# A graph-attention and LSTM kernel: the last two edge units share one step, and the last four node blocks are finished with buffers of their own

## The chip, the cores and the metric

The kernel runs on one core of a Trainium2 chip. The metric is the device time of one execution in microseconds. The engines are TensorE (PE, its weight loads PEld), VectorE (DVE), ScalarE (ACT), GpSimd (POOL) and SyncE (SP). Each works through a queue of its own in program order, and they meet only through semaphores.

## What is computed

One layer of graph attention over 3125 nodes of 256 features (four heads of 64) and 53125 edges sorted by destination, then an LSTM with a running sum over the sequence of nodes. Cut to what matters:

```python
h = layernorm(x) @ W                                  # 4 heads of 64
e = leaky_relu(a_src[src] + a_dst[dst], 0.2)
e = exp(e - segment_max(e, dst)[dst])
out = segment_sum(e / segment_sum(e, dst)[dst] * h[src], dst) + bias
x = x + out
# then, on y = layernorm(x)[None]:
gates = y @ W_ih.T + b_ih + b_hh + h_prev @ W_hh.T     # LSTM, 256 wide
x = x + 2 * hs + prefix sums and suffix sums of argmax(logits) * hs
```

## The kernel before

A first stage (to about 75 us) normalises x, writes a table of rows h with the source logit to DRAM and sets up 26 *units*: pieces of 2048 edges (16 tiles of 128) with a window of 128 nodes. The second stage (to about 669 us) aggregates the units; it is where the change lies. The third runs the LSTM over 125 parallel chains, and the fourth forms the running sums and stores the output.

In the second stage every engine runs `step(i)`. In step i unit i is summed: VectorE multiplies the gathered rows of 12 of its 16 tiles by their weights (`messages`, L929, in three parts), ScalarE those of the other four (L588), and TensorE adds them into one PSUM bank with matmuls against a one-hot matrix (`add_up`, L708, four groups of four tiles). `grow_sum` (L941) adds the bank to the running sums of the window in `acc`. In the same step unit i+1 is prepared: its logits are copied out of the gathered rows (`logits`, L875), turned by TensorE, its maxima are formed (`run_maxima`, `split_maxima`, `node_maxima`), and `weights` (L917 to L923) ends in `el`, of which ScalarE makes the weights with Exp (L579, L580). The one-hot of unit i+2 is made (`spread`, L861) and the edges of unit i+3 are loaded. GpSimd gathers the rows of unit i+1 with 16 indirect DMAs (L490). SyncE stores `acc` (`acc_out`, L381), waits until it is stored and loads the next window (`acc_load`, L387); the DRAM array node_acc carries the sums from unit to unit, so the load of a window or of a finished block has to follow the store of the unit before.

With each unit one *block* of 125 nodes counts as finished. Block j (27 of them, with repetitions) goes through these: SyncE's `fin_load` (L399, L400) loads its sums and its x after the store of unit j-1; VectorE's `fin_sum` (L949 to L967, 15 instructions) divides, adds x and computes mean and deviation, and `fin_norm` (L973) writes `y`; TensorE's `fin_turn` (L716) transposes y, ScalarE's `fin_turned` (L593) copies it to `yT`, TensorE's `fin_project` (L725, two halves of four slots, in banks 6 and 7) multiplies by the input weights, and ScalarE's `fin_projected` (L600) puts them into `xproj` with the bias. In a step, fin_sum(i) comes last on VectorE and block i-1 is normalised and projected. The transposed y lies in bank 6 as well, so fin_turn(j) waits until both halves of block j-1 have been read out of their banks.

`steps` (L290) runs step(0), then a hardware loop whose body is six steps (SPAN), four times for this input (units 1 to 24), and then `back`, which sums unit 25 and finishes blocks 24, 25 and 26 one after the other: fin_load(25), fin_sum(25), acc_out(25), fin_load(26), fin_sum(26), and so on. Only one buffer `done_acc` and two `xf` exist.

Of the kernel before, what the change touches and what calls it, by code (L numbers as in the profile page):

```python
# [10 lines left out]
I32 = mybir.dt.int32  # L11
# [36 lines left out]
def build(nc, x, src, dst, gnn_w, att_src, att_dst, gnn_bias, w_ih, w_hh, b_ih, b_hh,  # L48
# [9 lines left out]
    with ctx:  # L58
# [46 lines left out]
        with ExitStack() as c2:  # L105
# [33 lines left out]
            small = sb1("small", [24, 128])  # L139
            pad = sb1("pad", [128, 2, TILES])  # L140
            pad_rows = sb1("pad_rows", [128, MSG])
            stats1 = sb1("stats1", [WIN, XB, 6])
            mean1 = sb1("mean1", [WIN, NW, 2])
            rstd1 = sb1("rstd1", [WIN, NW])
            tmp = sb1("tmp", [WIN, 3, NW])
# [7 lines left out]
            edge_ends = sb1("edge_ends", [1, 2, EU])  # L153
            per_slot = sb1("per_slot", [SL, 2, EU])
# [10 lines left out]
            win_top = sb1("win_top", [SL, NW])  # L165
            win_below = sb1("win_below", [SL, NW])
# [28 lines left out]
            def sem2(name):  # L195
# [16 lines left out]
            done_acc = sb2("done_acc", [WIN, MSG])  # L212
            xf = [sb2(f"xf{q}", [WIN, D]) for q in range(2)]
# [18 lines left out]
            rden = sb2("rden", [WIN, HEADS])  # L232
            stats = sb2("stats2", [WIN, 6])
            meanvar = sb2("meanvar2", [WIN, 2])
            var = sb2("var2", [WIN, 1])
            lnvar = sb2("lnvar", [WIN, 1])
            rstd = sb2("rstd2", [WIN, 1])
            t2 = sb2("t2", [WIN, 1])
# [14 lines left out]
             ident_ready, ohf_ready, cand_ready, vmax_ready, split_step, act_msg_ready) = map(sem2, (  # L253
# [4 lines left out]
                 "vmax_ready", "split_step", "act_msg_ready"))  # L258
            (mx_stored, acc_stored, fin_in, xn_ready, xn_stored, fin_step, var_ready, ln_ready, rstd_ready, norm_step,
             y_ready, yT_psum, yT_ready, proj_psum, proj_done) = map(sem2, (  # L260
                 "mx_stored", "acc_stored", "fin_in", "xn_ready", "xn_stored", "fin_step", "var_ready2", "ln_ready",
                 "rstd_ready", "norm_step", "y_ready", "yT_psum", "yT_ready", "proj_psum", "proj_done"))
            (wt_psum, wt_copied, wmag_ready, wrow_ready, wrow_psum, wtop1_ready, wtop_psum, wscale_step, w16_ready, ln_loaded) = map(sem2, (
                "wt_psum", "wt_copied", "wmag_ready", "wrow_ready", "wrow_psum", "wtop1_ready", "wtop_psum", "wscale_step",
                "w16_ready", "ln_loaded"))
# [10 lines left out]
            yT_p = bank[6][:, 0:2 * WIN].rearrange("p (a n) -> p a n", a=2)  # L276
            proj_p = [bank[6 + j][:, 0:4 * WIN].rearrange("p (s n) -> p s n", s=4) for j in range(2)]
# [12 lines left out]
            def steps(eng, step, back):  # L290
# [15 lines left out]
            def _(sp):  # L306
# [82 lines left out]
                def fin_load(u, m):  # L389
# [8 lines left out]
                    first = unit(sp, 2, u, NW - 1) * WIN  # L398
                    sp.dma_start(done_acc[:, :], node_acc[bass.ds(first, WIN), :]).then_inc(fin_in, 16)  # L399
                    sp.dma_start(xf[m % 2][:, :], x[bass.ds(first, WIN), :]).then_inc(fin_in, 16)  # L400

                def fin_store(u, m):
# [5 lines left out]
                    sp.dma_start(x_new[bass.ds(first, WIN), :], xf[m % 2][:, :]).then_inc(xn_stored, 16)  # L408

                def step(i, m, k):  # L410
                    if m > 0:
                        fin_store(i - 1, m + 5)
# [8 lines left out]
                def back(u, m, groups):  # L421
                    fin_store(u - 1, m + 5)
                    fin_load(u, m)
                    acc_out(u, m)
                    fin_store(u, m)
                    fin_load(u + 1, m + 1)
                    fin_store(u + 1, m + 1)
# [25 lines left out]
                steps(sp, step, back)  # L453

            @block.gpsimd
            def _(pool):
# [39 lines left out]
                steps(pool, lambda i, m, k: gather(i + 1, m + 1), lambda u, m, groups: None)  # L496

            @block.scalar
            def _(act):
# [71 lines left out]

                def shrinkage(u, m):
# [17 lines left out]
                def fin_turned(j):  # L590
                    act.wait_ge(yT_psum, j + 2)
                    act.wait_ge(proj_psum, 2 * j + 2)
                    act.activation(yT[:, :, :], yT_p, ACT.Copy).then_inc(yT_ready, 1)  # L593
# [23 lines left out]
                def back(u, m, groups):  # L617
                    messages(u, m)
                    fin_turned(u - 1)
                    fin_projected(u - 1, 0)  # L620
                    fin_projected(u - 1, 1)
                    fin_turned(u)
                    fin_projected(u, 0)
                    fin_projected(u, 1)
                    fin_turned(u + 1)
                    fin_projected(u + 1, 0)
                    fin_projected(u + 1, 1)
# [15 lines left out]
                steps(act, step, back)  # L643

            @block.tensor
            def _(pe):
# [51 lines left out]
                def add_up(u, m, g):  # L698
# [987 lines left out]
```

## Time and profile before

| | us |
|---|---|
| median of 3 runs | 973.73 (971.45 to 975.56) |
| the profiled execution | 972.98 |
| its span | 971.1 |

| engine | busy us (share) |
|---|---|
| PE | 737.0 (76%) |
| DVE | 731.4 (75%) |
| ACT | 536.8 (55%) |
| POOL | 405.6 (42%) |

Around the profiled execution's span lie 1.9 us. The shares are averages over four stages with different limits. "L12" is line 12 of the kernel before; a tile is named where it is written, before "<-", and read, behind it. Idle time and its releaser stand in square brackets; "issue" is time in which the engine waited for nothing that the profile shows. GpSimd's and SyncE's instructions are issues of DMAs, so they have a start and a short duration, while the transfer lands later.

### The profile page before, as it was taken

The page shows a single profiled execution, that of the slowest core. Times are in us where ns is not written, and L with a number is a line of the kernel's source. Part 1 is how long each engine was busy: PE and PEld are TensorE (multiplying, and loading weights), DVE is VectorE, ACT ScalarE, POOL GpSimd, SP SyncE. Part 2 cuts the span into 40 slices and gives each one's busy share as a digit, 9 for nine tenths or more (in the row PEclk, how much of TensorE's full clock was granted, in tenths as well). Part 3 has the DMA queues.
Part 4 walks back from the last instruction along what each step waited for, and adds up shares of the span by engine and source line. Part 5 has one row for each costly group of instructions (what it writes and reads, how often), then busy time and mean ns, then how long its engine had stood idle before and what let it go on. Part 6 is the DMA issues. An engine that isn't in the chain of part 4 may idle for free. (4 is left out here: it accounts for less than half of the span.)

```text
span 971.1 us, 31744 instructions
## 1 busy us (share of the span) xinstructions
PE 737.0 (76%) x10818; PEld 639.3 (66%) x10818; DVE 731.4 (75%) x2254; ACT 536.8 (55%) x1483; POOL 405.6 (42%) x437
## 2 busy tenths in 40 slices
PE   3662268777788876787776788775999999999476
PEld 2541146665566665666665666665999999999356
DVE  5662578888778877887886888844688888888597
ACT  2442234456544555454564544644788888888533
POOL 2006777777777777677776777100000000000000
PEclk9786579999888887899998888998899999999789
DMA  9547445555656555456655556214200000000004
GB/s 238 159 138 136 111 136 144 154 146 148 141 146 147 146 139 145 130 145 142 154 143 131 148 147 141 62 49 105 38 4 0 0 0 4 0 0 0 3 0 133
DMA packets 78977, 98.35 MB, mean 101 GB/s; under 512 B 23538, under 2 KB 65553, under 8 KB 78865
## 3 DMA queue, kind: packets, MB, share of 16 engines
q0 software_dynamic: 19968, 56.26, 23.5%
q1 hardware_dynamic: 54342, 36.64, 15.0%
q10 hardware_dynamic: 4556, 4.30, 1.5%
q14 instruction: 81, 0.66, 0.2%
q8 instruction: 30, 0.49, 0.2%
HBM read 79.65 MB, written 17.49 MB: 100 GB/s over the span
## 5 line engine op out<-in xcount | busy, mean ns | idle before, releaser
L490 POOL DMA_INDIRECT work<-node_table,src_p x416 | 399.3, 960 | 204.4 <-issue 128.9
L708 PE MATMUL bank<-work 128*128 128x260 f32 x832 | 246.2, 453 | 22.8 <-DVE work L929 21.7
L1302 PE MATMUL bank<-h,w 128*128 128x62 f16 (+2 forms) x7296 | 229.9, 193 | 6.9 <-issue 4.5
L1302 PEld LDWEIGHTS bank<-h,w 128*128 128x128 f16 x7296 | 226.5, 98 | 10.5 <-issue 8.4
L708 PEld LDWEIGHTS bank<-work 128*128 128x128 f32 x832 | 179.3, 224 | 64.7 <-DVE work L929 30.4
L1540 POOL MEMSET zeros<- 128x512 f32 x1 | 0.5, 530 | 307.0 <-POOLq L1192 307.0
L725 PE MATMUL bank<-yT,wihT 128*128 128x125 f32 x864 | 110.6, 282 | 1.7 <-ACT yT L593 1.7
L725 PEld LDWEIGHTS bank<-yT,wihT 128*128 128x128 f32 x864 | 102.3, 195 | 3.5 <-ACT yT L593 2.5
L588 ACT ACTIVATE work<-work,prob_a 128x65 f32<-128x65 f32 x416 | 102.6, 372 | 1.7 <-issue 1.7
L929 DVE TENSOR_TENSOR work<-work,bank 128x1040 f32<-128x1040 f32 x78 | 97.7, 1255 | 0.1
L575 ACT ACTIVATE shrink<-dm 128x4 f32<-128x4 f32 x26 | 5.3, 205 | 154.8 <-DVE acc L936 138.1
L600 ACT ACTIVATE arena<-bank,biasT 128x125 f32 x216 | 69.6, 503 | 22.5 <-issue 12.2
L674 PE MATMUL bank<-ident,slog 128*64 128x128 f32 x26 | 8.5, 327 | 92.1 <-DVE slog L875 85.4
L593 ACT ACTIVATE yT<-bank 128x250 f32<-128x250 f32 x27 | 10.3, 381 | 111.6 <-PE bank L716 98.3
L1359 ACT ACTIVATE gates<-bank,down_i 128x248 f32<-128x248 f32 (+2 forms) x114 | 53.5, 469 | 24.9 <-PE bank L1302 19.5
L1342 ACT ACTIVATE bank<-arena,seed_i 128x372 f32 (+4 forms) x114 | 66.4, 583 | 0.9 <-PE bank L1294 0.9
L674 PEld LDWEIGHTS bank<-ident,slog 128*64 128x64 f32 x26 | 3.1, 118 | 96.2 <-issue 96.2
L861 DVE TENSOR_TENSOR work<-bank,node_id 128x2048 bf16<-128x2048 f32 x27 | 61.8, 2290 | 0.9
L1401 DVE TENSOR_TENSOR ig_fc<-gates 128x248 f32<-128x248 f32 (+2 forms) x114 | 47.7, 418 | 17.1 <-ACT gates L1360 13.1
L563 ACT ACTIVATE work<-bank 128x1024 bf16<-128x1024 bf16 x54 | 53.8, 1059 | 7.5 <-PE bank L667 7.5
L570 ACT ACTIVATE work<-work 128x2048 f32<-128x2048 bf16 x26 | 49.7, 1911 | 1.0 <-issue 1.0
L1412 DVE SCALAR_TENSOR_TENSOR h<-gates,th 128x124 f16<-128x124 f32 (+2 forms) x114 | 33.1, 290 | 12.7 <-ACT th L1367 1.1
(211 smaller groups left out, 1052.2 us busy)
## 6 DMA issues: line engine op xcount, KB each, us to landing
work<-node_table,src_p POOLq DMA_INDIRECT x416
done_acc<-node_acc SPq DMA_DIRECT2D x27, 127.0 KB
acc<-node_acc SPq DMA_DIRECT2D x26, 130.0 KB
node_acc<-acc SPq DMA_DIRECT2D x26, 130.0 KB
xf<-in_x SPq DMA_DIRECT2D x27, 125.0 KB
x_new<-xf SPq DMA_DIRECT2D x27, 125.0 KB
node_table<-arena SPq DMA_DIRECT2D x5, 577.5 KB
node_acc<-arena SPq DMA_DIRECT2D x5, 568.8 KB
```

The source lines that it names most:

```text
L490: pool.indirect_dma_start(out=gath[t][:, i, :], out_offset=None, in_=table, in_offset=bass.IndirectOffsetOnAxis(src_p[t][:, i:i + 1], 0)). ...
L563: act.activation(onehotT[:, OT * g:OT * g + OT, :], oht_p[g].rearrange("p (i e) -> p i e", i=OT), ACT.Copy).then_inc(oht_ready, 1)
L570: act.activation(onehot, onehot_h[m % 2], ACT.Copy).then_inc(ohf_ready, 1)
L588: act.activation(rows, rows, ACT.Copy, scale=prob_a[m % 2][:, i - DVE_TILES, h:h + 1]).then_inc(act_msg_ready, 1)
L600: act.activation(xproj[:, s, :, bass.ds(5 * w, 5)].rearrange("p k c -> p c k"), proj_p[half][:, s % 4, :].rearrange("p (c k) -> p c k", c= ...
L708: last = pe.matmul(agg_p, onehot[:, i, :], gath[m % 3][:, i, 0:MSG], start=(i == 0), stop=(i == TILES - 1))
L725: last = pe.matmul(proj_p[half][:, s % 4, :], wihT[:, a, 128 * m:128 * m + 128], yT[:, a, :], start=(a == 0), stop=(a == 1))
L861: dve.tensor_tensor(onehot_h[q], pidx_p[q][:, 0:TILES].unsqueeze(2).to_broadcast([128, TILES, 128]), node_id[q][:, :].unsqueeze(1).to_broa ...
L929: dve.tensor_tensor(rows, rows, prob_p[:, GT * j:GT * j + GT, :].unsqueeze(3).to_broadcast([128, GT, HEADS, HR]), ALU.mult).then_inc(msg_r ...
L1302: last = pe.matmul(dest[:, s - slots[0], ca:cb], w16[:, wpart, kk, 128 * m:128 * m + 128], h16[q][:, part, kk, ca:cb], start=False, stop=f ...
L1342: act.activation(ifg_p[q][:, :, ca:cb], xproj[:, 2:8, bass.ds(k, 1), a - lo:b - lo].rearrange("p s k c -> p s (k c)"), ACT.Copy, scale=up) ...
L1359: act.activation(g[:, 2:6, :], ifg_p[q][:, 0:4, ca:cb], ACT.Sigmoid, scale=down).then_inc(act_done[q], 1)
```

## The change

The buffers: `done_acc` and `xf` get three slots, and so do the small tiles of fin_sum (`rden`, `stats`, `meanvar`, `var`, `rstd` and others); some tiles of the first stage (`small`, `pad_rows`, `mean1`, `tmp`, `edge_ends`, `per_slot`, `win_top`, `win_below`) move into the arena, and ScalarE now waits for the two pad stores too. The loop runs one time less (three times), and six steps follow it in straight-line code: four as in the loop, `ahead` (unit 23) and `finale` (units 24 and 25).

- `ahead`: VectorE leaves out fin_sum(23); ScalarE does its messages of unit 24 right after the weights, ahead of the copy of the transposed one-hot of unit 25 and of block 22's projections.
- `finale` prepares unit 25 while unit 24 is summed, then sums unit 25 at once. ScalarE widens the one-hot of unit 25 in four parts (`whole_part`), each as soon as a group of unit 24 is added. VectorE finishes blocks 23 and 24 together (`fin_two`), between the messages of unit 25 and its grow_sum; then fin_norm(23), fin_norm(24), fin_sum(25), fin_norm(25), fin_sum(26), fin_norm(26). TensorE projects blocks 23 to 26 behind unit 25. Their y is transposed into bank 4, so that fin_turn waits only for yT, and each half of fin_project waits for its own bank; the last block goes in four pairs of slots to four banks (0, 2, 6, 7), each read out as it is done. The loads of step 24 for units 26 and 27 are gone.
- In every step SyncE's fin_load no longer waits for fin_sum of the block before; it loads x first and the sums second, and reads the block's number from `units_i` for each of the two.

In the diff the four `finale` stand in the order SyncE, ScalarE, TensorE, VectorE.

```diff
-                groups = eng.value_load(groups_i[0:1, 0:1], min_val=4, max_val=MOST)
-                with eng.Fori(0, groups) as k:
+                whole_groups = eng.value_load(groups_i[0:1, 0:1], min_val=3, max_val=MOST - 1)
+                with eng.Fori(0, whole_groups) as k:
                     for m in range(1, SPAN + 1):
                         step(SPAN * k + m, m, k)
-                back(eng.snap(groups * SPAN + 1), 1, groups)
+                for m in range(1, SPAN - 1):
+                    step(SPAN * whole_groups + m, m, whole_groups)
+                ahead(SPAN * whole_groups + SPAN - 1, SPAN - 1, whole_groups)
+                finale(eng.snap(whole_groups * SPAN + SPAN), SPAN, whole_groups)
...
+                def x_load(u, slot):
+                    first = unit(sp, 2, u, NW - 1) * WIN
+                    sp.dma_start(xf[:, slot, :], x[bass.ds(first, WIN), :]).then_inc(fin_in, 16)
+                def done_load(u, slot):
                     after(sp, acc_stored, 16 * u)
                     sp.sem_inc(waited, 1)
-                    after(sp, xn_ready, u)
-                    sp.sem_inc(waited, 1)
+                    first = unit(sp, 2, u, NW - 1) * WIN
+                    sp.dma_start(done_acc[:, slot, :], node_acc[bass.ds(first, WIN), :]).then_inc(fin_in, 16)
...
+                def finale(i, m, k):
+                    u = i + 1
+                    fin_load(i, m)
+                    acc_out(i, m)
+                    x_load(u, 2)
+                    acc_load(u, m + 1)
+                    done_load(u, 2)
+                    fin_store(i - 1, (m + 5) % 2)
+                    acc_out(u, m + 1)
+                    sp.wait_ge(y_ready, i + 1)
+                    sp.sem_inc(waited, 1)
+                    sp.wait_ge(xn_stored, 16 * i + 16)
+                    sp.sem_inc(waited, 1)
+                    x_load(u + 1, 1)
+                    done_load(u + 1, 1)
...
+                def whole_part(u, m, g):
+                    act.wait_ge(agg_done, GROUPS * u + 2 * GROUPS + g + 1)
+                    act.sem_inc(waited, 1)
+                    tiles = slice(GT * g, GT * g + GT)
+                    act.activation(onehot[:, tiles, :], onehot_h[m % 2][:, tiles, :], ACT.Copy).then_inc(ohf_part, 1)
...
+                def finale(i, m, k):    
+                    u = i + 1
+                    for g in range(GROUPS):
+                        whole_part(u, m + 1, g)
+                    weights(u, m + 1)
+                    shrinkage(u, m + 1)
+                    messages(u, m + 1)
+                    for j in range(3):
+                        fin_turned(i - 1 + j, True)
+                        fin_projected(i - 1 + j, 0)
+                        fin_projected(i - 1 + j, 1)
+                    fin_turned(u + 1, True)
+                    last_projected(u + 1)
...
+                def finale(i, m, k):
+                    u = i + 1
+                    turn_logits(u, m + 1)
+                    add_up(i, m, 0)
+                    turn_ends(u, m + 1)
+                    add_up(i, m, 1)
+                    tile_maxima(u, m + 1)
+                    add_up(i, m, 2)
+                    expand(u, m + 1)
+                    add_up(i, m, 3)
                     for g in range(GROUPS):
+                        add_up(u, m + 1, g, True)
+                    for j in range(3):
+                        fin_turn(i - 1 + j, True)
+                        fin_project(i - 1 + j, 0, True)
+                        fin_project(i - 1 + j, 1, True)
+                    fin_turn(u + 1, True)
+                    last_project(u + 1)
...
+                def fin_two(j):
+                    chain(dve.reciprocal(rden[:, two, :], total[:, :, :, HD]))
+                    chain(dve.tensor_tensor(total[:, :, :, 0:HD], total[:, :, :, 0:HD],
+                                            rden[:, two, :].unsqueeze(3).to_broadcast([WIN, 2, HEADS, HD]), ALU.mult))
+                    dve.tensor_tensor(xr, xr, total[:, :, :, 0:HD], ALU.add).then_inc(xn_ready, 2)
...
+                def finale(i, m, k):
+                    u = i + 1
+                    messages(i, m, 0)
+                    logits(u, m + 1, k)
+                    messages(i, m, 1)
+                    run_maxima(u, m + 1)
+                    messages(i, m, 2)
+                    split_maxima(u, m + 1)
+                    node_maxima(u, m + 1, k)
+                    shrink_sum(i, m, k)
+                    weights(u, m + 1)
+                    messages(u, m + 1, 0)
+                    grow_sum(i, m)
+                    messages(u, m + 1, 1)
+                    messages(u, m + 1, 2)
+                    fin_two(i - 1)
+                    shrink_sum(u, m + 1, k)
+                    grow_sum(u, m + 1)
+                    fin_norm(i - 1, 1)
+                    fin_norm(i, 0)
+                    fin_sum(u, 2)
+                    fin_norm(u, 2)
+                    fin_sum(u + 1, 1)
+                    fin_norm(u + 1, 1)
```

## Rows read from the trace of the kernel before

**Rows 1.** Busy time by stage: us, five engines with counts, granted clock, DMA share, GB/s
```profile
612.80:632.80 20.00, 14.19 (x117) 12.00 (x117) 17.73 (x56) 12.63 (x36) 0.00 (x0) 1.00 0.18 46
...
660.20:669.00 8.80, 6.39 (x35) 5.88 (x36) 0.00 (x0) 2.91 (x9) 0.00 (x0) 0.70 0.01 2
```

**Rows 2.** Timeline of DVE: start, duration, line, tiles, idle before; first step of loop bodies
```profile
140.62 0.22 DVE L875 COPY slog<-work 128x64 f32<-128x64 f32 x1 [0.97 <-issue]
...
263.62 0.22 DVE L875 COPY slog<-work 128x64 f32<-128x64 f32 x1 [3.10 <-issue]
...
513.13 0.22 DVE L875 COPY slog<-work 128x64 f32<-128x64 f32 x1 [3.41 <-issue]
```

**Rows 3.** Timeline of DVE, units 24 and 25 and the last blocks
```profile
610.09 0.20 DVE L923 TENSOR_SCALAR el<-ez 128x64 f32<-128x64 f32 x1
...
614.39 0.21 DVE L875 COPY slog<-work 128x64 f32<-128x64 f32 x1
...
623.04 2.29 DVE L861 TENSOR_TENSOR work<-bank,node_id 128x2048 bf16<-128x2048 f32 x1
...
626.67 0.55 DVE L917 TENSOR_REDUCE by_edge<-bank 128x128 f32<-128x384 f32 x1
...
628.07 0.20 DVE L923 TENSOR_SCALAR el<-ez 128x64 f32<-128x64 f32 x1
...
632.85 3.53 DVE L929 TENSOR_TENSOR work<-work,bank 128x1040 f32<-128x1040 f32 x3
...
640.88 0.18 DVE L949 RECIPROCAL rden<-done_acc 125x4 f32<-125x4 f32 x1 [4.18 <-DMA xf<-in_x]
...
645.68 0.43 DVE L941 TENSOR_TENSOR acc<-acc,bank 128x260 f32<-128x260 f32 x1
...
655.18 0.18 DVE L949 RECIPROCAL rden<-done_acc 125x4 f32<-125x4 f32 x1 [8.75 <-DMA xf<-in_x]
...
659.62 0.41 DVE L973 TENSOR_SCALAR y<-xf,meanvar,rstd 125x256 f32<-125x256 f32 x1 [0.18 <-DVE rstd L967]
```

**Rows 4.** Timeline of PE, the same stretch
```profile
615.79 2.02 PE L708 MATMUL bank<-work 128*128 128x260 f32 x8 [0.78 <-DVE work L929]
...
634.14 8.97 PE L708 MATMUL bank<-work 128*128 128x260 f32 x32 [3.78 <-DVE work L929]
...
643.88 3.84 PE L725 MATMUL bank<-yT,wihT 128*128 128x125 f32 x32 [0.56 <-ACT yT L593]
...
650.30 3.83 PE L725 MATMUL bank<-yT,wihT 128*128 128x125 f32 x32 [0.56 <-ACT yT L593]
...
661.48 5.71 PE L725 MATMUL bank<-yT,wihT 128*128 128x125 f32 x32 [0.56 <-ACT yT L593]
```

**Rows 5.** Timeline of ACT, the same stretch
```profile
626.37 1.91 ACT L570 ACTIVATE work<-work 128x2048 f32<-128x2048 bf16 x1
...
649.87 0.38 ACT L593 ACTIVATE yT<-bank 128x250 f32<-128x250 f32 x1 [0.68 <-PE bank L716]
...
667.40 1.26 ACT L600 ACTIVATE arena<-bank,biasT 128x125 f32 x4 [0.68 <-PE bank L725]
```

**Rows 6.** Timeline of POOL: a late first gather, and the very last gather
```profile
528.48 0.97 POOL L490 DMA_INDIRECT work<-node_table,src_p  x1 [2.93 <-DVE src_p L851]
...
609.27 0.94 POOL L490 DMA_INDIRECT work<-node_table,src_p  x1 [0.31 <-issue]
```

**Rows 7.** Timeline of SyncE's DMA issues, the tail
```profile
647.32 0.38 SPq L381 DMA_DIRECT2D node_acc<-acc  x1
...
650.86 0.32 SPq L399 DMA_DIRECT2D done_acc<-node_acc  x1
```

**Rows 8.** SyncE's loads of a number from units_i: count, ns min/median/max, first and last start
```profile
L303 SPq TENSOR_LOAD <-units_i x215: 263/272/1340, 51.3 to 656.5; - x108
```

**Rows 9.** SyncE's waits: line, releaser, us in total, times, longest
```profile
SPq L365 <- DVE mnew L908: 48.8, 13, 23.9
```

**Rows 10.** What ended VectorE's idle time before fin_sum's reciprocal: us, times
```profile
  DMA xf<-in_x: 15.2, 7
```

More of the change, by code:

```diff
@@ L276, in build @@
             yT_p = bank[6][:, 0:2 * WIN].rearrange("p (a n) -> p a n", a=2)
+            yT_end_p = bank[4][:, 0:2 * WIN].rearrange("p (a n) -> p a n", a=2)
+            last_p = [bank[b][:, 0:2 * WIN].rearrange("p (s n) -> p s n", s=2) for b in (0, 2, 6, 7)]
             proj_p = [bank[6 + j][:, 0:4 * WIN].rearrange("p (s n) -> p s n", s=4) for j in range(2)]
@@ L397, in fin_load, with fin_store @@
                     sp.sem_inc(waited, 1)
[L398 to L402, printed above, removed]
+                    x_load(u, m % 2)
+                    done_load(u, m % 2)
+                def fin_store(u, slot):
                     sp.wait_ge(xn_ready, u + 1)
@@ L419, in step @@
                     acc_load(i + 1, m + 1)
[L421 to L427, printed above, removed]
+                def finale(i, m, k):
[5 more added lines that the diff above has]
+                    done_load(u, 2)
+                    fin_store(i - 1, (m + 5) % 2)
+                    acc_out(u, m + 1)
[5 more added lines that the diff above has]
+                    done_load(u + 1, 1)
+                    fin_store(i, m % 2)
+                    fin_store(u, 2)
+                    fin_store(u + 1, 1)
                     sp.wait_ge(xn_stored, 16 * u + 48)
@@ L452, in _ @@
                 state_in(1, 1)
-                steps(sp, step, back)
+                steps(sp, step, step, finale)
             @block.gpsimd
@@ L495, in _, with step @@
                 gather(0, 0)
-                steps(pool, lambda i, m, k: gather(i + 1, m + 1), lambda u, m, groups: None)
+                def step(i, m, k):
+                    gather(i + 1, m + 1)
+                steps(pool, step, step, step)
             @block.scalar
@@ L615, in step, with ahead, last_projected @@
                         fin_projected(i - 1, 1)
[L617 to L627, printed above, removed]
+                def ahead(i, m, k):
+                    messages(i, m)
+                    fin_turned(i - 1)
+                    shrinkage(i + 1, m + 1)
+                    whole(i + 1, m + 1)
+                    weights(i + 1, m + 1)
+                    messages(i + 1, m + 1)
+                    turned(i + 2, m + 2)
+                    fin_projected(i - 1, 0)
+                    fin_projected(i - 1, 1)
+                def last_projected(j):
+                    w = unit(act, 2, j, NW - 1)
+                    for p in range(4):
+                        act.wait_ge(last_psum, p + 1)
+                        act.sem_inc(waited, 1)
+                        for s in range(2 * p, 2 * p + 2):
+                            act.activation(xproj[:, s, :, bass.ds(5 * w, 5)].rearrange("p k c -> p c k"),
+                                           last_p[p][:, s % 2, :].rearrange("p (c k) -> p c k", c=5),
+                                           ACT.Identity, bias=biasT[:, s:s + 1]).then_inc(proj_done, 1)
+                def finale(i, m, k):
[11 more added lines that the diff above has]
+                    last_projected(u + 1)
                 turned(0, 0)
@@ L642, in _ @@
                 act.wait_ge(edges_out, 96)
-                steps(act, step, back)
+                act.wait_ge(pads_out, 32)
+                steps(act, step, ahead, finale)
             @block.tensor
@@ L817, in _ @@
                 pe.wait_ge(w16_ready, 4)
-                steps(pe, step, back)
+                steps(pe, step, step, finale)
             @block.vector
@@ L837, in chain @@
                         ins.then_inc(signal, 1)
-                        dve.wait_ge(signal, count * u + n)
+                        dve.wait_ge(signal, (count * u if base is None else base) + n)
+                    chain.count = lambda: n
                     return chain
@@ L991, in step, with ahead @@
                     weights(i + 1, m + 1)
-                    fin_sum(i, m)
-                def back(u, m, groups):
-                    for j in range(DVE_TILES // GT):
-                        messages(u, m, j)
-                    fin_norm(u - 1, m + 5)
-                    fin_sum(u, m)
-                    shrink_sum(u, m, groups)
-                    grow_sum(u, m)
-                    fin_norm(u, m)
-                    fin_sum(u + 1, m + 1)
-                    fin_norm(u + 1, m + 1)
+                    if finish:
+                        fin_sum(i, m % 2)
+                def ahead(i, m, k):
+                    step(i, m, k, False)
+                def finale(i, m, k):
[22 more added lines that the diff above has]
+                    fin_norm(u + 1, 1)
                 n = 0
@@ L1189, in _ @@
                 weights(0, 0)
-                steps(dve, step, back)
+                steps(dve, step, ahead, finale)
         with ExitStack() as c4:
```

163 lines of the change are left out of this document (99 added, 64 removed).

## Prediction

> **What bounds the kernel now.** I read the page by stages first, then the timelines of VectorE, TensorE, ScalarE and SyncE around the end of the second stage, since the change leaves the third and fourth stages alone. The second stage is not bound by one engine but by a closed ring: step i's VectorE work is almost gapless, GpSimd's gathers take nearly a whole step, and SyncE's chain of store, wait, load, store fills the step too. SyncE waited for VectorE's new maxima in only 13 steps [rows 9]; in the later steps it never did, and VectorE had to wait for the finished block's load seven times [rows 10], five of them in the loop (2.3 us of the 15.2; the other two, 4.18 and 8.75, are the tail's [rows 3]).
>
> Three things stand out. First, the loop's own cost: VectorE stands still, with nothing to wait for, on the first instruction of each repeated loop body: 3.10 us at 263.62 and 3.41 at 513.13, the first and the last of three. On the first pass, at 140.62, it was 0.97 [rows 2]. Leaving the loop costs nothing of that sort: the messages of unit 25 start at 632.85 right behind the step [rows 3]. Second, in step 24 VectorE prepares units nobody uses. Third, the tail: after grow_sum(25) ends at 646.11 come store, load (650.86, 3.5 us after the store's issue [rows 7]), fin_sum at 655.18, y at 659.62, projections to 667.2 and their last read-out to 668.66 [rows 3 to 5]. From grow_sum's end G to that last read-out are 22.55 us. This stretch has to shrink or begin earlier; I follow its end, 668.66, to its new place.
>
> **The change part by part.**
>
> *The loop runs three times.* Step 19 is now entered by falling out of the loop. The stall of 3.41 us goes [rows 2]; by the exit at 632.85 nothing replaces it. Six steps are straight-line code now, as a loop's first pass is. The trace shows this for VectorE, and its reading as instruction fetch is mine. The Trainium skill (Runtime: NRT & Kernel Launch, "Instruction fetch mechanics") says that a taken branch to code outside the current pages breaks the sequential prefetch and stalls the engine until the page is there, and that streaming straight code is mostly hidden; the trace agrees, with 3.41 us at a repeat and none at the exit, and by that rule the sum below keeps its 3.4.
>
> *SyncE's fin_load.* It reads the block number twice. One read takes 0.27 us [rows 8], with the register operations and gaps around it some 0.6, and one wait less gives back 0.1: 0.5 us more on SyncE per step. Behind it are queued state_out, state_in, acc_out and acc_load. Where SyncE waits for VectorE it has time to spare and this is hidden: 12 of its 13 waits, without the longest, make 24.9 us, 2.1 each [rows 9]. They lie in the first 14 steps and, all but hidden, in step 23; in the nine steps 15 to 23 I count it as having none. So it costs between 0 and 9 x 0.5 = 4.5 us. VectorE in most of those steps still has a little room before it needs the block, so I take 1.5. Dropping the wait for fin_sum is worth nothing, as that was always long done.
>
> *GpSimd's limit.* Its gather of unit 22 waited 2.93 us for its indices, behind the stall at 513, where 0.31 is usual [rows 6]. With gathers back to back behind it, the last gather can move forward by 2.6 us at most. Net of these three parts the beginning of `finale` moves by 3.4 - 1.5 = 1.9 us (bounds -1.1 and 3.4, with logits(25) held to 2.6). The numbers below are in the clock of the trace before, without this shift.
>
> *ahead.* weights(24) ends at 610.29 [rows 3], and fin_sum(23), which covered the Exp on ScalarE, is gone: a wait of 0.2 us appears, then 1.2 us of messages. logits(25) cannot come before 611.8 and need not come after 614.39, where it stood without waiting; the last gather is issued by 610.21 [rows 6] and has to land. I take 612.2. ScalarE's messages of unit 24 come first and the projections of block 22 slip by 4 us; nobody waits, as y goes to bank 4.
>
> *finale up to the weights of unit 25.* From logits(25) to the end of el took 614.39 to 628.27, 13.9 us. Spread and run_ends of unit 26 and the index go, and grow_sum moves behind: 623.04 to 626.67 is 3.63, of which 0.42 (shrink_sum) stays. So 10.7 us, and el(25) ends at 622.9 instead of 628.27 [rows 3]. TensorE has two more operations to interleave but its groups took 2.02 us each [rows 4] and fit.
>
> *Unit 25 summed.* A new wait: ScalarE's Exp stands behind whole_part(3), which waits for the last group of unit 24. That group comes behind expand(25), at about 621.0 to 623.0; a quarter of 1.91 us [rows 5] makes it 623.7, and the weights are there at 623.95. VectorE's three messages are 3.53 [rows 3], with grow_sum(24) among them: 627.9. TensorE starts at 625.65 and needs four groups of 2.02, so 633.7; in the back part before they took 8.97 [rows 4], part of it at the lower clock.
>
> *fin_two* stands at 627.9 to 633.8: one fin_sum of 15 instructions took from 655.18 to 659.62, less 0.18 idle, 4.3 us or 0.28 each [rows 3]; the pair has 20, two of them twice as wide: 5.6 + 0.3 = 5.9. It is beside TensorE's groups. shrink_sum and grow_sum give G = 634.8. acc_load(25) is issued about 3.5 us after acc_out(24) (as 647.32 to 650.86 [rows 7]), lands at some 633.4, and just fits. For a stretch at the lower clock in the groups I add 0.6: G = 635.4, 10.7 earlier than 646.11. With all groups at the lower clock, twice 8.1, it would be 8 later.
>
> *The tail.* Before, block 24 was projected 6.42 us ahead of block 25 (643.88 and 650.30), of which 3.84 is projection [rows 4] and the rest the read-out of the second half (1.26), the transposition and the copy (0.38) in a row [rows 5]. With y transposed beside the read-out, a period is 3.83 + 0.22 + 1.26 + 0.43 = 5.7. But four blocks now stand behind G instead of three. Block 23's projection starts at G + 1.6 (y at 645.68 + 0.34, and 1.86 from y to projection as 659.62 to 661.48); three periods give G + 18.7; the last block's pairs need 3.83 and, as only the last pair is read out behind them, 0.85: G + 23.4. The store, load and fin_sum of block 26 end near G + 13 and are hidden. So the tail itself gets 0.8 us longer, although its DMA gap of 8.75 us [rows 3] is gone: TensorE and ScalarE by turns take its place. The block before ran its last projection in 5.71 at clock 0.70 [rows 1, 4], and I take the new ones at the full clock, since the pauses between them are short; each at the lower clock would add 1.9.
>
> **The sum.** 635.4 + 23.4 = 658.8 against 668.66: 9.9 us. With the shift of 1.9: 11.8 us. 972.98 - 11.8 = 961.2 for the profiled execution; the median of the runs is 0.75 above it, so 961.9. The moved tiles of the first stage and the wait for the pads cost nothing: these stores are behind us by 75 us.
>
> **The rivals.**
> - *The loop's stall moves instead of going* (a fetch somewhere in the six steps, about 3.4 us once). For it: the code after the loop is longer than ever before. Against: 632.85 [rows 3]. 965.3. By the skill's rule above it should not occur.
> - *The lower clock takes the tail.* TensorE pauses 1.5 to 2 us between projections; the trace has it at the lower clock for part of the groups behind the pause of 3.78 us and for the last projection [rows 4]. Four times 1.9 and 1.7 in the groups: 9 us lost, 971.
> - *SyncE becomes the ring's bound in all steps*: 22 x 0.5 = 11 us given back, about 971. Against it: the 24.9 us of spare time [rows 9].
> - *Slower than before*: straight-line code starves VectorE. If each of the six steps paid 3.4 us, that is 20.4, plus the 3.4 not won: 986. It decides from four such stalls on (13.3 us of gain used up). Against it: the first pass of the body is straight code too, and its entry cost 0.97 [rows 2].
>
> **Chances.** Forecast 0.67; stall moved 0.13; lower clock 0.08; SyncE 0.08; slower 0.04. The likeliest case has its bounds from SyncE (0 to 4.5 against 1.5), logits(25) (0.4 early, 2.2 late) and the clock: 957.5 to 967. To hold 8 in 10 I go to 969. A measurement of this kernel can tell about 0.5%, 4.9 us: faster by more, 0.86; within, 0.09; slower, 0.05.
>
> **What would show it.** In the changed profile: no idle "issue" of 3.4 us before logits(20); logits(25) with a small wait on the gather; `el` of unit 25 about 10.7 us behind logits(25); fin_two of 5.9 us ending beside the last group of unit 25; from grow_sum(25) to the last read-out 23 to 24 us with no DMA wait before the last fin_sum longer than 2 us; projections 5.7 us apart. Wrong would be: issue gaps within the straight steps, steps 15 to 22 longer than before by 0.5 each, or projections of 5.7 us duration.

## The result

The changed kernel runs in 966.32 us (median of 20 runs) against 973.94 us (20 runs). The ratio is 0.9933, 95% interval 0.9912 to 0.9955: 0.45 to 0.88% faster, some 6.5 us by the ratio. The profiled execution has a span of 964.3 us against 971.1.

These 6.8 us divide unevenly among the stages. The stage boundary is VectorE's first instruction of the LSTM stage, the next one TensorE's agreement test at its end.

| | before, us | after, us | difference |
|---|---|---|---|
| to the start of the LSTM stage | 669.06 | 656.03 | -13.0 |
| LSTM stage | 242.8 | 248.2 | +5.4 |
| last stage | 59.3 | 60.0 | +0.8 |

The last stage took between 58.2 and 62.6 us in the traces of all twelve versions, so its 0.8 us says nothing.

**The finish of the second stage.** VectorE's timeline after, the rows that answer to [rows 2, 3]:

```profile
510.10 0.22 DVE L967 COPY slog<-work 128x64 f32<-128x64 f32 x1
...
604.84 0.20 DVE L1015 TENSOR_SCALAR el<-ez 128x64 f32<-128x64 f32 x1
...
609.57 0.22 DVE L967 COPY slog<-work 128x64 f32<-128x64 f32 x1 [3.02 <-DMA work<-node_table,src_p]
...
619.50 0.20 DVE L1015 TENSOR_SCALAR el<-ez 128x64 f32<-128x64 f32 x1
620.79 1.24 DVE L1021 TENSOR_TENSOR work<-work,bank 128x1040 f32<-128x1040 f32 x1 [1.10 <-ACT bank L614]
...
624.58 0.20 DVE L1070 RECIPROCAL rden<-done_acc 125x8 f32<-125x8 f32 x1
...
630.97 0.17 DVE L1090 TENSOR_SCALAR rstd<-rstd 125x2 f32<-125x2 f32 x1
...
631.74 0.43 DVE L1033 TENSOR_TENSOR acc<-acc,bank 128x260 f32<-128x260 f32 x1
...
640.65 0.18 DVE L1042 RECIPROCAL rden<-done_acc 125x4 f32<-125x4 f32 x1 [2.28 <-DMA done_acc<-node_acc]
```

Logits(20) at 510.10 comes without the stall of 3.41 us. Logits(25) waits 3.02 us for GpSimd's last gather. The Exp behind the parts of the one-hot costs 1.10 us at 620.79. fin_two runs from 624.58 to 631.14, and grow_sum(25) ends at 632.17. The last fin_sum's DMA wait is 2.28 us, where it was 8.75.

TensorE, which answers to [rows 4]:

```profile
622.50 8.91 PE L771 MATMUL bank<-work 128*128 128x260 f32 x32 [2.59 <-DVE acc L1033]
632.63 0.41 PE L783 MATMUL bank<-ident,y 125*128 125x125 f32 x2 [1.23 <-DVE y L1097]
633.70 3.81 PE L795 MATMUL bank<-yT,wihT 128*128 128x125 f32 x32 [0.66 <-ACT yT L628]
637.34 0.38 PE L783 MATMUL bank<-ident,y 125*128 125x125 f32 x2
639.42 3.81 PE L795 MATMUL bank<-yT,wihT 128*128 128x125 f32 x32 [1.71 <-ACT yT L628]
...
645.15 3.81 PE L795 MATMUL bank<-yT,wihT 128*128 128x125 f32 x32 [1.71 <-ACT yT L628]
...
650.88 3.81 PE L826 MATMUL bank<-yT,wihT 128*128 128x125 f32 x32 [1.71 <-ACT yT L628]
```

The projections stand 5.72 to 5.73 us apart, all at the full clock, and each transposition (0.38) follows the projection before it at once and no longer waits for its read-out. ScalarE's last read-out ends at 655.64, 23.5 us after grow_sum(25).

**The LSTM stage.** TensorE's first matmuls of the stage, before and then after:

```profile
670.47 6.64 PE L1302 MATMUL bank<-h,w 128*128 128x61 f16 x214 [0.91 <-ACT bank L1342]
680.76 21.50 PE L1302 MATMUL bank<-h,w 128*128 128x62 f16 x620 [3.66 <-issue]
```

```profile
657.44 3.68 PE L1444 MATMUL bank<-h,w 128*128 128x61 f16 x119 [0.91 <-ACT bank L1484]
665.91 5.69 PE L1444 MATMUL bank<-h,w 128*128 128x62 f16 x124 [4.79 <-issue]
674.30 5.88 PE L1444 MATMUL bank<-h,w 128*128 128x62 f16 x150 [2.71 <-issue]
```

Before, TensorE stood once for 3.66 us with nothing to wait for; after, twice, 7.5 us in sum. The code of this stage is the same. Between the gaps it ran exactly 124 matmuls, which makes 256 instructions with their 124 weight loads and 8 semaphore instructions. The trace's packets of TensorE's own instruction queue (16 KB each) say what ended the gaps; start in us and duration in ns:

```
before   661.40  945     678.16 1231    682.68  959    687.41 1219
after    634.98 1382     663.06 1248    671.32 1415    675.72  932
```

TensorE went on 1.4 to 1.6 us after the end of the packets at 678.16, 663.06 and 671.32. Before, the packet at 661.40 had come well ahead of the reload, whose first data moved at 669.9; after, the reload began at 656.9 and both packets came later than that. At the same time the SyncE queue reloads x1 from x_new, 3.1 MB, issued as the stage starts. The windows of the changed kernel (columns as in [rows 1]) show the DMA engines 0.99 busy in these 13 us:

```profile
656.00:669.00 13.00, 7.30 (x183) 6.87 (x184) 5.53 (x20) 5.87 (x13) 0.00 (x0) 0.78 0.99 228
669.00:680.00 11.00, 8.29 (x218) 8.15 (x216) 5.14 (x18) 5.90 (x17) 0.00 (x0) 0.79 0.20 27
```

That gives the theory to test (A): the fetches of TensorE's code stand behind the reload. The rival (B): the stage pays for the change itself or for its own first pass through new code.

### The profile page after: what moved, and what is told of

It reads as the page before. It is cut to its first block and busy times, and to the rows that moved or that the text cites. A ratio compares the mean times of both kernels' runs of the same rounds, so it can differ in the third digit from the quotient of the medians.

```text
span 964.3 us, 31685 instructions
## 1 busy us (share of the span) xinstructions
PE 733.1 (76%) x10801; PEld 637.2 (66%) x10801; DVE 726.0 (75%) x2240; ACT 534.9 (55%) x1484; POOL 407.5 (42%) x437
## 5 line engine op out<-in xcount | busy, mean ns | idle before, releaser
L795 PE MATMUL bank<-yT,wihT 128*128 128x125 f32 x832 | 104.6, 279 | 4.1 <-ACT yT L628 4.1
L795 PEld LDWEIGHTS bank<-yT,wihT 128*128 128x128 f32 x832 | 96.7, 192 | 5.6 <-issue 4.7
L635 ACT ACTIVATE arena<-bank,biasT 128x125 f32 x208 | 66.4, 501 | 21.0 <-issue 12.0
L953 DVE TENSOR_TENSOR work<-bank,node_id 128x2048 bf16<-128x2048 f32 x26 | 59.6, 2291 | 0.8
L591 ACT ACTIVATE work<-bank 128x1024 bf16<-128x1024 bf16 x52 | 51.7, 1056 | 7.5 <-PE bank L727 7.5
L1504 ACT ACTIVATE gates<-bank,down_i 128x124 f32<-128x124 f32 (+2 forms) x114 | 41.8, 367 | 8.2 <-PE bank L1444 7.9
```

What stands on the lines that cost most here:

```text
L591: act.activation(onehotT[:, OT * g:OT * g + OT, :], oht_p[g].rearrange("p (i e) -> p i e", i=OT), ACT.Copy).then_inc(oht_ready, 1)
L635: act.activation(xproj[:, s, :, bass.ds(5 * w, 5)].rearrange("p k c -> p c k"), proj_p[half][:, s % 4, :].rearrange("p (c k) -> p c k", c= ...
L795: last = pe.matmul(proj_p[half][:, s % 4, :], wihT[:, a, 128 * m:128 * m + 128], yT[:, a, :], start=(a == 0), stop=(a == 1))
L953: dve.tensor_tensor(onehot_h[q], pidx_p[q][:, 0:TILES].unsqueeze(2).to_broadcast([128, TILES, 128]), node_id[q][:, :].unsqueeze(1).to_broa ...
```

## The experiments

**The reload moved to the last stage, in the changed kernel (late_after) and in the one before (late_before).** The same edit in both, shown from the changed kernel:

```diff
-                for lo, hi in PARTS:
-                    sp.dma_start(x1[lo:hi], x_new.rearrange("(w p) f -> p w f", p=WIN)[lo:hi]).then_inc(x_back, 16)
-                sp.wait_ge(x_back, 32)
                 sp.wait_ge(again_ready, 1)
...
                 sp.dma_start(blin[:, :], b_lin.partition_broadcast(128)).then_inc(blin_in, 16)
+                for lo, hi in PARTS:
+                    sp.dma_start(x1[lo:hi], x_new.rearrange("(w p) f -> p w f", p=WIN)[lo:hi]).then_inc(x_late, 16)
...
+                dve.wait_ge(x_late, 32)
                 for p in range(len(pieces)):
                     add_prefix(p)
```

> The changed kernel with one difference: the 3.1 MB reload of x1 from x_new, which starts together with the LSTM stage and keeps all DMA engines busy for its first 13 us, is issued at the start of the last stage instead, and VectorE waits for it ahead of its first add_prefix. Theory A (the LSTM stage became 5.1 us longer because two of TensorE's instruction fetches, at 663 and 671 us, stand behind this reload): TensorE's idle times of 4.79 and 2.71 us called issue in the first LSTM steps go or fall below 1 us, the stage gets 6 to 7.5 us shorter, and the kernel with it, if the reload is hidden in the last stage (needed some 40 us after its issue). Rival B (a fetch after a taken branch or a first pass costs this anyway, DMA or not): the two idle times stay within 1 us and the time is as that of the changed kernel.

> The kernel before with the same edit: x1 is reloaded at the start of the last stage. Theory A: the one idle time of 3.66 us that TensorE has in the first LSTM steps of the kernel before goes, and the kernel gets 3 to 4 us faster; against late_after it then shows the worth of the change without the fetches: 12 to 13 us. Rival B: the idle time stays, no difference.

Measured: late_after 956.4 us (7 runs), ratio to the kernel before 0.9835 (0.9804 to 0.9865); late_before 966.51 us (10 runs), 0.9942 (0.9915 to 0.997). TensorE in late_after, then the windows of the same two lengths as above:

```profile
653.06 11.44 PE L1441 MATMUL bank<-h,w 128*128 128x61 f16 x367 [0.91 <-ACT bank L1481]
664.72 3.98 PE L1441 MATMUL bank<-h,w 128*128 128x62 f16 x124 [0.22 <-issue]
669.11 3.98 PE L1441 MATMUL bank<-h,w 128*128 128x62 f16 x124 [0.41 <-issue]
673.60 3.99 PE L1441 MATMUL bank<-h,w 128*128 128x62 f16 x124 [0.51 <-issue]
```

```profile
651.70:664.70 13.00, 11.81 (x371) 11.32 (x370) 10.00 (x36) 11.13 (x28) 0.00 (x0) 1.00 0.02 4
664.70:675.70 11.00, 10.06 (x320) 9.69 (x320) 8.31 (x30) 8.52 (x25) 0.00 (x0) 1.00 0.02 4
```

The long gaps are gone; what is left every 124 matmuls is 0.2 to 0.5 us. 371 matmuls are done in 13 us instead of 183. The LSTM stage takes 238.9 us in late_after and 238.8 in late_before, so it has the same length with both, and the reload cost it 9.3 us in the changed kernel and 4.0 in the one before. Theory A is borne out, and by more than I expected in the changed kernel: to the 7.5 us of gaps come matmuls at the lower clock behind each (124 in 5.69 us instead of 3.98, at a granted clock of 0.62 instead of 1.00). Without this effect the change is worth 956.4 against 966.51, 10 us.

**Where TensorE's code lies (pad_after).**

```diff
+                for _ in range(96):
+                    pe.sem_inc(waited, 1)
                 pe.wait_ge(const_done, 1)
                 pe.wait_ge(w_in, 16)
```

> The changed kernel with 96 semaphore instructions more at the very start of TensorE's queue, where TensorE waits for its inputs anyway. Nothing else differs but where TensorE's code lies against the borders of its fetches. Theory A (the changed kernel pays two fetch gaps, 4.79 and 2.71 us, because both fall into the 13 us of the x_new reload; the phase decides): with the border 96 instructions earlier the first of these fetches is asked for during the last projections, ahead of the reload, and one gap of 2 to 4 us is left; the LSTM stage is 243 to 245 us instead of 248.2, the kernel 3 to 5 us faster. Rival B (the change's own stage, its clock or its buffers cost the LSTM stage the 5 us): 248 us again.

967.23 us (10 runs), ratio 0.9959 (0.9928 to 0.9989). The LSTM stage took 246.9 us, with two gaps:

```profile
661.67 6.10 PE L1446 MATMUL bank<-h,w 128*128 128x61 f16 x196 [0.91 <-ACT bank L1486]
671.60 6.19 PE L1446 MATMUL bank<-h,w 128*128 128x62 f16 x124 [3.83 <-issue]
679.35 5.83 PE L1446 MATMUL bank<-h,w 128*128 128x62 f16 x183 [1.56 <-issue]
```

The padding moved the border: the first gap comes after 196 matmuls and not after 119. But two gaps were left, 5.4 us in sum, and the stage won 1.3 us where I expected 3 to 5; in time nothing was won. The first border did what was expected: its packet came at 650.64, ahead of the reload (661.1), and cost nothing. But the next two (668.96 and 676.31) fell into the reload instead.

So the place of the code has a part in it, but so has the moment. In sums_after (below) TensorE's code is unchanged, and yet the first gap comes after 243 matmuls, one border of 124 later: the packet that came at 663.06 in the changed kernel came at 656.57 there, just ahead of the reload's first data at 656.64. Gaps of 3.21 and 0.99 us were left, and a stage of 246.2. What sets the size of one late fetch's delay stays open.

**The reload in the middle of the stage (mid_after).**

```diff
             def _(sp):
+                sp.wait_ge(cell_ready[0], 30)
                 for lo, hi in PARTS:
```

> The changed kernel with the reload of x1 held back until VectorE has finished 30 cell updates of the first half, in the middle of the LSTM stage. Theory A (what hurts is the reload's traffic beside TensorE's fetches, one of 256 instructions every 4.2 us while TensorE is the bound): no gap at the start of the stage, but 2 to 3 gaps of 2 to 5 us in the 13 us of the reload; the stage stays at 246 to 250 us. Rival B (only the entry of the stage is sensitive, where the first loop's code is new): no gaps anywhere and 239 us, as with the late reload.

957.55 us in one run. The stage took 243.7 us. At its start the largest gap is 0.9 us. The reload's data moved from 777.8 to 793.2, and at its end there is one gap of 3.19:

```profile
784.81 4.85 PE L1445 MATMUL bank<-h,w 128*128 128x62 f16 x148
790.18 2.06 PE L1445 MATMUL bank<-h,w 128*128 128x63 f16 x62 [0.52 <-DVE h L1555]
795.43 4.81 PE L1445 MATMUL bank<-h,w 128*128 128x63 f16 x101 [3.19 <-issue]
```

The gap goes where the reload goes, which rules out that only the entry of the stage is sensitive. The stage is 4.8 us longer than with the late reload, and not 7 to 11. The expectation counted a fetch every 4.2 us, as at the start of the stage, but here TensorE fetched nothing from 705.6 to 792.6 us: it ran its loop over and over. Its queue had one packet in the whole reload, at 792.56, at the start of the next loop, and the gap is there. Up to there TensorE ran on at a granted clock of 1.00 beside the full DMA engines:

```profile
777.80:792.20 14.40, 13.85 (x445) 13.60 (x442) 12.49 (x45) 11.96 (x35) 0.00 (x0) 1.00 1.03 220
```

So the reload costs TensorE nothing here but its late fetch and what follows from it.

**The taken branch alone (peel_before).** Here the kernel before keeps its old end part:

```diff
-                groups = eng.value_load(groups_i[0:1, 0:1], min_val=4, max_val=MOST)
-                with eng.Fori(0, groups) as k:
+                whole = eng.value_load(groups_i[0:1, 0:1], min_val=3, max_val=MOST - 1)
+                with eng.Fori(0, whole) as k:
                     for m in range(1, SPAN + 1):
                         step(SPAN * k + m, m, k)
-                back(eng.snap(groups * SPAN + 1), 1, groups)
+                for m in range(1, SPAN + 1):
+                    step(SPAN * whole + m, m, whole)
+                groups = eng.snap(whole + 1)
+                back(eng.snap(whole * SPAN + SPAN + 1), 1, groups)
```

> The kernel before with the loop run three times and its body once more as straight-line code, then the old end part: the removed taken branch alone. Theory A (a repeat costs VectorE 3.4 us, straight code nothing, and where TensorE's fetches fall in the LSTM stage depends on the length of the code): no issue gap over 1 us before logits(20), the second stage 3 us shorter, 0 to 4 us of it given back or won again in the LSTM stage. Rival B (the gap moves into the straight-line steps): the second stage is within 1 us of the kernel before.

966.9 us (12 runs), ratio 0.9945 (0.9916 to 0.9973). Logits(20) follows logits(19) by 18.7 us, where it was 23.7 with the branch. The second stage ends 5.9 us earlier. All of it comes from logits(20) on: logits(19), the last ahead of the code that differs, stands at 489.50 against 489.43. The remaining branches still cost 3.18 and 2.91 us, VectorE's logits(8) and logits(14):

```profile
262.42 0.22 DVE L878 COPY slog<-work 128x64 f32<-128x64 f32 x1 [3.18 <-issue]
...
386.58 0.28 DVE L878 COPY slog<-work 128x64 f32<-128x64 f32 x1 [2.91 <-issue]
```

No such gap appears in the straight steps, so A holds in kind for the branch. TensorE's gap in the LSTM stage was 3.61 us, as before.

**Branch and reload together, without the finish (late_peel_before).** The edits of late_before and peel_before, on the kernel before.

> The kernel before with the late reload and the last loop body as straight-line code: the two effects of the loop and the fetches without the new finish. Theory A (the effects add up): 966.5 of late_before less 3.4 to 5.4 gives 961 to 963 us, which leaves 5 to 7 us of late_after's 956.4 to the finish itself (ahead, finale, own buffers and banks). Rival B (the finish is worth all of the difference of 10 us to late_before): 966 us.

965.3 us (6 runs), ratio 0.9926 (0.9897 to 0.9955). Only 1.2 us less than late_before, short of A; in the profile the second stage is 2.5 us shorter. By the medians the last branch is thus worth between 1 and 5 us, and these runs can't say it closer. What is left to the finish is 965.3 less 956.4, 9 us, give or take some 4 by the two intervals; the two medians come from different sessions, in which the kernel before had 973.9 and 972.26.

The profiles narrow it down. From logits(19), ahead of which only SyncE's fin_load differs among the six, to the end of the stage:

| | reload early, us | reload late, us |
|---|---|---|
| kernel before | 179.6 | 180.5 |
| with the last body straight | 173.6 | 176.9 |
| changed kernel | 166.8 | 168.5 |

The branch is worth 6.0 and 3.6 us there, the finish 6.8 and 8.5. In both pairs the finish is the greater part.

**No branch back at all (late_peel3_after).** The changed kernel with the late reload, the body once in the loop and three times behind it:

```diff
-                whole_groups = eng.value_load(groups_i[0:1, 0:1], min_val=3, max_val=MOST - 1)
-                with eng.Fori(0, whole_groups) as k:
+                looped = eng.value_load(groups_i[0:1, 0:1], min_val=1, max_val=MOST - 3)
+                with eng.Fori(0, looped) as k:
                     for m in range(1, SPAN + 1):
                         step(SPAN * k + m, m, k)
+                for n in range(2):
+                    at = eng.snap(looped + n) if n else looped
+                    for m in range(1, SPAN + 1):
+                        step(SPAN * at + m, m, at)
+                whole_groups = eng.snap(looped + 2)
```

> The changed kernel with the late reload, and with the loop body run once in the loop and three times as straight-line code (units 7 to 25), so that no branch back is taken in this stage. Theory A (each branch back costs VectorE 3.2 to 3.6 us, and straight code nothing): the two idle times called issue before logits(8) and logits(14) go, the second stage gets 5 to 7 us shorter than in the kernel with the late reload, and the kernel runs in 949 to 952 us. Rival B (GpSimd's 416 gathers, 1.25 us each, are the bound behind it): VectorE's gaps turn into waits for the gathers, and under 2 us are won.

954.63 us (5 runs), ratio 0.9806 (0.9783 to 0.983): the fastest version, though 1.8 us under late_after is within what the runs can tell. Both gaps went, and waits for the gather appear before logits(8) and logits(25), among others:

```profile
260.64 0.22 DVE L972 COPY slog<-work 128x64 f32<-128x64 f32 x1 [1.07 <-DMA work<-node_table,src_p]
...
605.22 0.22 DVE L972 COPY slog<-work 128x64 f32<-128x64 f32 x1 [3.97 <-DMA work<-node_table,src_p]
```

That is rival B. GpSimd's 416 gathers run back to back at 1.25 us from 74.7 to 602.2 us, with one pause over 0.4 us. Before, the last gather was issued by 610.2 [rows 6] with five such pauses of 10.1 us in sum. In late_after, with both branches left, the last gather already ended at 600.8 us with one such pause. So GpSimd has no room to take up what VectorE wins in the loop.

**SyncE's second read (one_read_after).**

```diff
-                    x_load(u, m % 2)
-                    done_load(u, m % 2)
+                    after(sp, acc_stored, 16 * u)
+                    sp.sem_inc(waited, 1)
+                    first = unit(sp, 2, u, NW - 1) * WIN
+                    sp.dma_start(done_acc[:, m % 2, :], node_acc[bass.ds(first, WIN), :]).then_inc(fin_in, 16)
+                    sp.dma_start(xf[:, m % 2, :], x[bass.ds(first, WIN), :]).then_inc(fin_in, 16)
```

> The changed kernel, but in the steps SyncE's fin_load reads the block number once and issues the sums first and x second, as before the change (the three slots and the finale stay). Theory A (the second read costs SyncE 0.5 us in every step, and where its chain is the ring's bound, steps 13 to 19, VectorE pays it): steps 13 to 19 get 2 to 4 us shorter in sum and the kernel 2 to 3 us faster. Rival B (the read is hidden and steps 13 to 19 were slower by chance or by the DMA queues): no difference beyond 1 us.

966.99 us (12 runs), ratio 0.9934 (0.9904 to 0.9964), as the changed kernel's 0.9933. From logits(14) to logits(20) it took 120.7 us in this profile and 125.1 in the changed kernel's, which looks like A; but in late_after, with two reads, it took 119.0. The difference lies between executions. The medians speak for B, a hidden read, but their two intervals leave room for some 3.6 us, so the 2 to 3 us of A are not shut out.

**Bank of its own for the transposed y, taken back (shared_after).**

```diff
-                    if at_end:
-                        pe.wait_ge(yT_ready, j)
-                    else:
-                        pe.wait_ge(proj_done, 8 * j + 8)
+                    pe.wait_ge(proj_done, 8 * j + 8)
...
-                        last = pe.transpose((yT_end_p if at_end else yT_p)[:, a, :], y[:, 128 * a:128 * a + 128], ident[0:WIN, 0:WIN])
+                        last = pe.transpose(yT_p[:, a, :], y[:, 128 * a:128 * a + 128], ident[0:WIN, 0:WIN])
...
-                    act.activation(yT[:, :, :], yT_end_p if at_end else yT_p, ACT.Copy).then_inc(yT_ready, 1)
+                    act.activation(yT[:, :, :], yT_p, ACT.Copy).then_inc(yT_ready, 1)
```

> The changed kernel, but blocks 23 to 26 transpose y into bank 6 again and wait until the block before is read out. The prediction had a block's period at 5.7 us with a bank of its own against 6.42 before. Theory A: the periods go from 5.73 to 6.4 us, grow_sum(25) to the last read-out from 23.5 to 25.5 us, three times 0.7. Rival B (the transposition was hidden either way): within 0.3 us of 23.5.

One run, 972.96 us. TensorE's tail:

```profile
634.53 3.81 PE L791 MATMUL bank<-yT,wihT 128*128 128x125 f32 x32 [0.66 <-ACT yT L628]
639.95 0.41 PE L779 MATMUL bank<-ident,y 125*128 125x125 f32 x2 [1.61 <-ACT arena L635]
641.01 5.44 PE L791 MATMUL bank<-yT,wihT 128*128 128x125 f32 x32 [0.65 <-ACT yT L628]
...
649.12 3.81 PE L791 MATMUL bank<-yT,wihT 128*128 128x125 f32 x32 [0.65 <-ACT yT L628]
...
655.60 3.81 PE L822 MATMUL bank<-yT,wihT 128*128 128x125 f32 x32 [0.65 <-ACT yT L628]
```

Two periods are 6.48 us, as A has it. The third is 8.11, since one projection ran in part at the lower clock (5.44). From grow_sum(25) to the last read-out are 27.5 us against 23.5. The bank is worth 2.3 us by itself (three times 0.75). The other 1.6 are the clock's and not the bank's: in late_after, pad_after, one_read_after and sums_after, which keep the bank, the first projection of the tail took 5.26 to 5.43 us, and the same stretch 24.9 to 25.1.

**fin_two undone (sums_after).**

```diff
-                    fin_two(i - 1)
+                    fin_sum(i - 1, 1)
+                    fin_sum(i, 0)
```

> The changed kernel, but blocks 23 and 24 are summed one after the other with two fin_sum instead of fin_two. Theory A (VectorE and TensorE are about level at unit 25, so that 6.6 us of fin_two just fit beside the four groups): two fin_sum take 8.6 us and grow_sum(25) ends 2 us later, measured from the start of the messages of unit 25. Rival B (TensorE's last group sets grow_sum): less than 0.5 us later.

One run, 966.32 us. From the start of unit 25's messages to the end of grow_sum(25) are 13.2 us (617.03 to 630.26) against 11.4 (620.79 to 632.17): 1.85 us later. A holds: VectorE sets this point, and joining two blocks is worth some 2 us.

## Why the prediction came out as it did

The direction and the range were right: 966.3 us lies in 957.5 to 969. The expected gain of 12 us was not: about 7 came. That the range held is in part luck: it was made for SyncE, logits(25) and the clock in the second stage, and the 5.4 us that used it up came from a stage that it did not consider. The step that failed is the opening one, that "the change leaves the third and fourth stages alone". It does leave their instructions alone. But TensorE fetches its code over the same DMA engines as the data, and the reload of x1 at the start of the LSTM stage delays those fetches; before, it cost the stage 4.0 us, after, 9.3. The 3.66 us gap was there to be seen in the trace of before, behind the 669 us at which the prediction stopped.

Point by point, in the second stage:

- **The stall of 3.4 us before logits(20)** is gone and did not come back elsewhere. The trace agrees with the Trainium skill (Runtime: NRT & Kernel Launch, "Instruction fetch mechanics") on the taken branch, 3.4 us before and none after. On straight code, whose streaming that section calls mostly hidden, it agrees only while the DMA engines are free: 0.2 to 0.5 us per 256 instructions in late_after, up to 4.79 us beside the reload.
- **SyncE's extra read**, taken at 1.5 us with bounds 0 to 4.5, shows no cost in the medians (0.1 us between the two ratios, give or take 3.6). So the bound of 0 fits them best, and the 1.5 that was taken is not refuted.
- **weights(24)** ends 5.25 us earlier than before, not 1.9, and **logits(25)** then waits for the gather: 609.57 against the forecast's 612.2 - 1.9 = 610.3. The limit by GpSimd was the right mechanism. But the last gather went out 3.5 us earlier (605.74 against 609.27), where the prediction allowed 2.6 at most, and the wait for it was 3.02 us and not small.
- **From logits(25) to el** 10.1 us were measured, 10.7 forecast; **fin_two** 6.6 us, 5.9 forecast. Its two double-width instructions took 0.69 us each where fin_sum's take 0.43, so 0.5 more and not 0.3, and the second of the two statistics cost 0.58 with the wait before it, twice the mean of 0.28. **grow_sum(25)** ended at 632.17, forecast 635.4 - 1.9 = 633.5. Part of the groups did run at the lower clock (8.91 us for 32 matmuls, against four times 2.02 at the full one).
- **The tail** from there took 23.5 us, forecast 23.4, with the period of 5.7 as worked out. The DMA wait before the last fin_sum was 2.28 us, just over the 2 that were named as the limit. The full clock held in this trace; in four of six others with the same tail one projection ran in part at the lower clock and cost 1.5 to 1.6 us, so the rival of the lower clock was right in kind and far too dear.
- **The sum** for the second stage was 11.8 us, and 13.0 were measured.

Of the rivals, none was this one. "SyncE in all steps", 11 us, is refuted by one_read_after, and "straight-line code starves VectorE" in the second stage by the missing gaps. The latter came near in kind: an engine did stand for want of code, but it was TensorE, in a stage that the change does not touch.

## What to carry to other kernels

An engine that runs through new code fast needs the DMA engines too. Before placing a large transfer, look for "issue" gaps on the engine that sets the stage's time, and put a transfer that is not needed soon where that engine fetches no code, in a stage where it does little or, as the middle of the LSTM stage suggests, inside a loop that it already repeats. Moving the reload was worth 6 us before the change and 10 after it. When code is added or a loop is unrolled, compare the later stages as well, although their text is the same. And before counting a stall as won, look at the engine with the least idle time behind it: here GpSimd's back-to-back gathers took back what the last two branches would have given.

## What the hardware showed that I had not expected

- The reload of 3.1 MB at the start of the LSTM stage held TensorE up for 9.3 us of the stage in one kernel and 4.0 in the other, at a DMA share of 0.99.
- A gap of 2.7 to 4.8 us on TensorE left it at the lower clock for a while: behind the longest 124 matmuls took 5.69 us at a granted clock of 0.62, against 3.98 in late_after at 1.00. This makes a late fetch dearer than its gap.
- While TensorE repeated a loop of the LSTM stage, its instruction queue moved nothing for more than 80 us (717.0 to 800.4 us in the changed kernel), against a packet about every 4.2 us in the code that it ran for the first time.
- Executions differ by up to 6 us from logits(14) to logits(20), where their code is the same (125.1 us in the changed kernel and 119.0 in late_after), through DMA waits and the clock. A cost of 0.5 us per step can't be read from two profiles; the medians of a dozen runs each had to decide.
